# Transposed tokens from the host, rearranged first loads, and a last stretch worked tile by tile

### What is the reference?

```python
q, k = rope(x @ wq), rope(x @ wk); v = x @ wv      # 16, 4 and 4 heads
band = (j <= i) & (j > i - 64)                     # window of 64 keys
allowed = band | ((j < 32) & (j <= i - 64))        # and the first 32 keys
attn = softmax(q @ k.T / sqrt(128) + where(allowed, 0, -inf)) @ v
x1 = layernorm(x + attn @ wo)                      # eps 1e-5
thought = LN(x1)[:, -1] @ agg_w + agg_b            # one row a sequence
for _ in range(4):
    thought = thought + gelu(LN(thought) @ d1_w + d1_b) @ d2_w + d2_b
gate = sigmoid(x1 @ gate_w + gate_b)
out = LN(x1 + gate * (thought @ bc_w + bc_b)) * out_gamma + out_beta
y = layernorm(x1 + out)
```

### What does the change do?

- The host stores the tokens of each chunk transposed as well. They are loaded in two pieces of 320 columns and split into high and low part straight from SBUF; the TensorE transposes are gone.
- First loads: the tokens' first piece and the key weights come first; the second weight part is issued from ScalarE's queue; the identity and the edge mask come later. The low part of the fourth weight part moves from GpSimd to VectorE and an earlier place. The value steps of the first chunk use two banks.
- The first four chunks take the narrow mask in all quads.
- In the last two stages the last four quads go by tile: tile 2 of both, then tile 3 of both. Tile 2's output product is issued between the last quads. In these last two tiles the residual and the gate bias are added on TensorE as a product with the identity and with a row of ones; VectorE's additions for them are gone.
- Behind the last quad the steps of tiles 2 and 3 are interleaved in another order, and two additions of the last final norm go from VectorE to GpSimd.

The core of the diff:

```diff
-PROJECT_LAST = {NCH * GROUPS - 3: {(0, "A"): (1, 1), (0, "B"): (1, 2), (1, "A"): (1, 3), (2, "A"): (2, "K"), (2, "B"): (2, 0), (3, "A"): (2, 1), (3, "B"): (2, 2)},
-                NCH * GROUPS - 2: {(0, "A"): (1, 3)}}
...
+PROJECT_LAST = {NCH * GROUPS - 4: {(0, "A"): (1, 1), (0, "B"): (1, 2), (1, "A"): (1, 3), (2, "A"): (2, "K"), (3, "A"): (2, 0), (3, "B"): (2, 1)},
+                NCH * GROUPS - 3: {(0, "A"): (1, 2), (0, "B"): (1, 3), (1, "A"): (2, "K"), (1, "B"): (2, 0), (2, "A"): (2, 1), (2, "B"): (2, 2), (3, "A"): (2, 3)},
+                NCH * GROUPS - 2: {}}
...
-for m in (0, 2):
-    for stage in (NCH * GROUPS - 2, NCH * GROUPS - 1):
-        WHERE += [(stage, m), (stage, m + 1)]
+WHERE += [(stage, m) for stage in (NCH * GROUPS - 2, NCH * GROUPS - 1) for m in (0, 1)]
+WHERE += [(stage, m) for m in (2, 3) for stage in (NCH * GROUPS - 2, NCH * GROUPS - 1)]
+CROSSED = NCH * 8 - 2
...
-OWN_LAST = {(12, "B"): ["OT0"], (13, "A"): ["OP0"], (13, "C"): ["BN0"], (14, "B"): ["NM0"], (15, "A"): ["X1T0"], (15, "B"): ["G0"]}
+OWN_LAST = {(12, "B"): ["OT0"], (13, "A"): ["OP0"], (13, "B"): ["BN0"], (14, "A"): ["NM0"], (14, "B"): ["X1T0", "ET"], (14, "C"): ["EP"], (15, "A"): ["G0", "EB"]}
...
+def part_of(name, n):
+
+    return slice(0 if n < BARE_CHUNK else EXT, KSPLIT) if name == "XT0" else slice(KSPLIT, XW)
...
+        turn_banks, y_banks, x1_banks, z_banks = (pj[0], s_ps[0]), (pj[1], s_ps[1]), (pj[0], pt_ps[1]), (pt_ps[0], pj[1])
...
-                    sp.wait_ge(misc_done, turned_of(n - 1) + 1)
-                if part == 0:
-                    sp.dma_start(x_in[0:EXT, 0, :], x_steps[n, 0:EXT, :]).then_inc(x_loaded, 16)
-                else:
-                    rows = x_steps[n, EXT + (part - 1) * 2 * P:EXT + part * 2 * P, :]
-                    sp.dma_start(x_in[:, 2 * part - 1:2 * part + 1, :], rows.rearrange("(t p) d -> p t d", p=P)).then_inc(x_loaded, 16)
+                    sp.wait_ge(x_split, 2 * n)
+                cols = slice(0, KSPLIT) if part == 0 else slice(KSPLIT, XW)
+                sp.dma_start(x_in[:, :, cols], xt_steps[n, :, :, cols]).then_inc(x_loaded[part], 16)
...
-            sp.dma_start(id_f[:], ident_f).then_inc(id_loaded, 16)
-            for part in (1, 2, 0):
-                load_x(0, part)
+            load_x(0, 0)
             sp.dma_start(stage_w[:, :, 0:P], w_all[:, :, 0:P]).then_inc(wk_loaded, 16)
+            load_x(0, 1)
             load_w(0)
             sp.dma_start(rope_sb[:], rope[0]).then_inc(rope_loaded, 16)
             sp.dma_start(id_bf[:], ident_bf).then_inc(c_loaded, 16)
             sp.dma_start(std_sb[:], mask_std).then_inc(c_loaded, 16)
-            sp.dma_start(edge_sb[:], mask_edge[0]).then_inc(edge_loaded, 16)
-            swap(0, "K")
-            swap(0, "E")
-            load_w(1)
-            for what in range(REP):
+            sp.dma_start(id_f[:], ident_f).then_inc(id_loaded, 16)
+            for what in PJOBS:
                 swap(0, what)
...
-                if m == 0:
+                if m == 0 and it >= NSTORE:
                     if g == 0:
-                        pe.wait_ge(edge_loaded, 16 if it < NSTORE else 32)
+                        pe.wait_ge(edge_loaded, 16)
                     last = mm(bank[:, :], id_bf[:], edge_sb[:], start=False, stop=True)
...
-                elif name in ("XT0", "XT1", "XTE"):
-                    if name == "XT0":
-                        pe.wait_ge(x_loaded, 16 * pieces_before(arg + 1))
-                    if name == "XTE":
-                        for k in range(KT):
-                            last = nc.tensor.transpose(misc[:, k * EXT:(k + 1) * EXT], x_in[0:EXT, 0, k * P:(k + 1) * P], id_f[0:EXT, 0:EXT])
-                    else:
-                        k = int(name[2])
-                        for t in range(TILES):
-                            last = nc.tensor.transpose(misc[:, t * P:(t + 1) * P], x_in[:, 1 + t, k * P:(k + 1) * P], id_f[:])
...
+            def turn(src, t, bank):
+                for k in range(KT):
+                    last = nc.tensor.transpose(bank[:, k * P:(k + 1) * P], src[:, t, k * P:(k + 1) * P], id_f[:])
+                last.then_inc(e_turned, 1)
+
+            def product(w, t, bank):
+
+                o = bank[:, 0:D]
+                if w == 0:
+                    if t == 2:
+                        pe.wait_ge(res_loaded, NCH * 32)
+                    mm(o, id_f[:], y[:, t, :], start=True, stop=False)
+                else:
+                    mm(o, v_lin[0:1, 0, DV:VW].broadcast_to([1, P]), v128[0:1, 0, :], start=True, stop=False)
+                pe.wait_ge(e_low, {(0, 2): 1, (1, 2): 2, (0, 3): 3, (1, 3): 4}[w, t])
+                for k in range(KT):
+                    for n, (a, b) in enumerate(((t_hi, og_hi), (t_hi, og_lo), (t_lo, og_hi))):
+                        last = mm(o, a[:, t - 2, k, :], b[:, w, k, :], start=False, stop=(k == KT - 1 and n == 2))
+                last.then_inc(e_done, 1)
...
+                            if name == "ET":
+                                pe.wait_ge(o_ready, NCH * 8 - 1)
+                                pe.wait_ge(rope_mul, first_job(NCH * GROUPS))
+                                turn(o_sb, 2, turn_banks[0])
+                            if name == "EP":
+                                product(0, 2, y_banks[0])
...
-            for t in (2, 3):
-                turn(o_sb, t, pj[t % 2])
-            for t in (2, 3):
-                pe.wait_ge(e_low, t - 1)
-                product(0, t, s_ps[t % 2])
-            for t in (2, 3):
-                pe.wait_ge(e_x1, t - 1)
-                turn(x1, t, pt_ps[t % 2])
-            for t in (2, 3):
-                pe.wait_ge(e_low, t + 1)
-                product(1, t, pj[t % 2])
+            turn(o_sb, 3, turn_banks[1])
+            product(1, 2, z_banks[0])
+            product(0, 3, y_banks[1])
+            pe.wait_ge(e_x1, 2)
+            turn(x1, 3, x1_banks[1])
+            product(1, 3, z_banks[1])
...
+                if pair < CROSSED:
+                    dst = o_sb[:, m:m + 2, g * REP * DV:(g + 1) * REP * DV].rearrange("p q (h d) -> p q h d", d=DV)
+                else:
+                    dst = o_sb[:, m, g * REP * DV:(g + 2) * REP * DV].rearrange("p (q h d) -> p q h d", q=2, d=DV)
...
-                elif name in ("XT0", "XT1", "XTE"):
-                    dve.wait_ge(xhi_ready, turns_before(arg) + ("XT0", "XT1", "XTE").index(name) + 1)
-                    x = arg % 2
-                    if name == "XTE":
-                        dst, hi, src = x_lo[:, x, :, 0:EXT], x_hi[:, x, :, 0:EXT], misc[:, 0:KT * EXT].rearrange("p (k n) -> p k n", k=KT)
-                    else:
-                        k = int(name[2])
-                        dst, hi, src = x_lo[:, x, k, EXT:], x_hi[:, x, k, EXT:], misc[:, :]
-                    v.tensor_tensor(dst, src, hi.bitcast(f32), ALU.subtract).then_inc(misc_read, 1)
+                elif name in ("XT0", "XT1"):
+                    dve.wait_ge(xhi_ready, 2 * arg + int(name[2]) + 1)
+                    x, cols = arg % 2, part_of(name, arg)
+                    v.tensor_tensor(x_lo[:, x, :, cols], x_in[:, :, cols], x_hi[:, x, :, cols].bitcast(f32), ALU.subtract).then_inc(x_split, 1)
...
             low_part(0)
             for what in PJOBS:
                 rotate(0, what)
-            for name, arg, idx in STEP["first"][3:]:
-                step(name, arg, idx, "first")
+                if what == 0:
+                    low_values()
+            for (name, arg, idx), bank in zip(STEP["first"][2:], (misc, s_ps[1])):
+                step(name, arg, idx, bank)
             low_part(1)
...
-                        if it == 0 and (q, place) == (1, "C"):
-                            low_part(2)
+                        if it == 0 and (q, place) in ((1, "C"), (3, "B")):
+                            low_part(2 if q == 1 else 3)
+            dve.wait_ge(f_sum, 2 * 6 + 2)
+            dve.wait_ge(f_beta, 2 * 6 + 2)
+            norm(0, 2, x1, y_banks[0][:, 0:D]).then_inc(e_x1, 1)
...
-            for t in (2, 3):
-                low(t - 1, t, pj[t % 2])
-            final("FA0", "tail", *E7)
-            for t in (2, 3):
-                dve.wait_ge(e_done, t - 1)
-                link(v.tensor_tensor(y[:, t, :], s_ps[t % 2][:, 0:D], y[:, t, :], ALU.add))
-                known(0, t, y)
-            for t in (2, 3):
-                if t == 2:
-                    dve.wait_ge(f_sum, 2 * 6 + 2)
-                    dve.wait_ge(f_beta, 2 * 6 + 2)
-                norm(0, t, x1, y).then_inc(e_x1, 1)
-            for t in (2, 3):
-                low(t + 1, t, pt_ps[t % 2])
-            final("FB0", "tail", *E7)
-            for t in (2, 3):
-                dve.wait_ge(e_done, t + 1)
-                v.tensor_tensor(z[:, t, :], pj[t % 2][:, 0:D], gate_b, ALU.add).then_inc(e_z, 1)
+            low(2, x1, 2, x1_banks[0])
+            final("FA0", *E7)
+            low(3, o_sb, 3, turn_banks[1])
+            gated(2)
```

(199 more changed lines are left out.)

138 lines of the change are left out of this document (50 added, 88 removed), and 2 rows, old and new, of the table FINAL_LAST.

### What does the profiler show before the change?

How to read it: one execution, slowest core, us unless ns; L and a number is a source line. 1 busy time by engine, 2 the same in 40 slices (tenths; PEclk the granted TensorE clock), 3 DMA queues, 4 the chain that set the end, 5 groups by cost and what they waited for, 6 DMA issues and landing times.

```text
span 689.0 us, 13418 instructions
## 1 busy us (share of the span) xinstructions
PE 606.9 (88%) x4640; PEld 485.0 (70%) x4640; DVE 501.7 (73%) x968; ACT 384.4 (56%) x965; POOL 346.1 (50%) x461
## 2 busy tenths in 40 slices
PE   5697999999999999999999988999797999995650
PEld 5575788888888888877766656787576777774540
DVE  4475667776786778666877777678597878996756
ACT  2244555665565556654555656475647576666721
POOL 1354344433453445424532333367768576898733
PEclk9898999999999999999999999999999999998965
DMA  5654456555633362537233263234823345442000
GB/s 162 164 146 115 132 142 144 134 156 143 142 93 104 94 148 68 139 98 171 62 94 93 68 152 70 47 86 100 179 61 93 93 104 138 119 111 78 31 31 30
DMA packets 73200, 74.74 MB, mean 108 GB/s; under 512 B 29351, under 2 KB 52138, under 8 KB 73134
## 3 DMA queue, kind: packets, MB, share of 16 engines
q1 hardware_dynamic: 73134, 73.90, 42.7%
HBM read 23.52 MB, written 7.61 MB: 45 GB/s over the span
## 4 chain that ended last, share of the span: by engine, by line
PE 63%; DVE 16%; issue 6%; POOL 5%; ACT 5%; DMA 4%; SPq 1%; ACTq 0%; DVEq 0%; POOLq 0%
PE pj L506 25%; PE s_ps L539 12%; PE misc L506 6%; PE pt_ps L555 6%; DVE rope_p L708 5%; PE pv_ps L570 4%; DMA rope_s<-rope_p 3%; POOL q_sb L1177 2%; PE misc L616 2%; DVE neg_max L712 2%; DVE fstats L729 1%; ACT prob L1011 1%; ACT d_w L1035 1%; PE s_ps L547 1%; PE misc L588 1%
## 5 line engine op out<-in xcount | busy, mean ns | idle before, releaser
L1177 POOL TENSOR_TENSOR q_sb<-rope_p,rope_s 128x512 f32<-128x512 f32 x124 | 162.0, 1308 | 203.6 <-DMA rope_s<-rope_p 130.5
L708 DVE TENSOR_TENSOR rope_p<-pj,rope_sb 128x1024 f32<-128x1024 f32 (+1 forms) x176 | 200.7, 1140 | 79.4 <-PE pj L506 71.8
L1011 ACT ACTIVATE prob<-s_ps,neg_max 128x128 f32<-128x128 f32 x512 | 146.3, 372 | 50.9 <-DVE neg_max L712 50.3
L506 PE MATMUL pj<-x_hi,w_hi 128*128 128x512 f32 (+1 forms) x352 | 150.3, 427 | 7.7 <-POOL w_lo L1240 4.7
L1019 ACT COPY prob_t<-pt_ps 128x512 f32<-128x512 f32 x128 | 75.0, 586 | 135.8 <-PE pt_ps L555 135.1
L539 PE MATMUL s_ps<-k_sb,q_sb 128*128 128x128 f32 x992 | 136.1, 281 | 6.4 <-issue 4.2
L506 PE MATMUL pj<-x_lo,w_hi 128*128 128x512 f32 (+1 forms) x352 | 135.2, 384 | 0.0
L506 PE MATMUL pj<-x_hi,w_lo 128*128 128x512 f32 (+1 forms) x352 | 134.7, 383 | 0.0
L539 PEld LDWEIGHTS s_ps<-k_sb,q_sb 128*128 128x128 f32 x992 | 124.4, 194 | 13.3 <-issue 7.7
L712 DVE TENSOR_REDUCE neg_max<-s_ps 128x4 f32<-128x512 f32 x128 | 87.0, 680 | 18.5 <-PE s_ps L544 13.3
L506 PEld LDWEIGHTS pj<-x_hi,w_hi 128*128 128x128 f32 x352 | 68.3, 194 | 27.4 <-issue 10.8
(11 more groups left out here) (165 smaller groups left out, 854.0 us busy)
## 6 DMA issues: line engine op xcount, KB each, us to landing
rope_s<-rope_p SPq DMA_DIRECT2D x288, 128.0 KB, 2.3
v_sb<-v_dram SPq DMA_DIRECT2D x32, 136.0 KB, 3.2
x_in<-x_steps SPq DMA_DIRECT2D x16, 256.0 KB, 3.0
y<-x_steps SPq DMA_DIRECT2D x16, 256.0 KB, 2.9
out<-d_w SPq DMA_DIRECT2D x15, 256.0 KB, 2.5
rope_s<-rope_p SPq DMA_DIRECT2D x32, 80.0 KB, 2.1
rope_s<-rope_p SPq DMA_DIRECT2D x32, 72.0 KB, 2.1
d_w<-d_t SPq DMA_DIRECT2D x8, 256.0 KB
```

Of the source, the lines that this page charges most:

```text
L506: last = mm(o, w(a, k), x(b, k), start=(k == 0 and n == 0), stop=(k == KT - 1 and n == 2))
L708: v.tensor_tensor(rope_p[:, job % RB, :, 0:n], bank[:, None, 0:n].broadcast_to([P, 2, n]), rope_sb[:, :, lo:hi], ALU.mult).then_inc(rope_m ...
L1011: last = sc.activation(prob[:, quad % 2, u, :], s_ps[quad % 2][:, u * KEYS:(u + 1) * KEYS], ACT.Exp, bias=neg_max[:, quad % 4, u:u + 1], s ...
L1177: gp.tensor_tensor(dst, c, s, ALU.add).then_inc(rope_add, 1)
```

### What were the times without the change?

| | |
|---|---|
| time, median of 3 | 695.11 us (694.86 to 695.81) |
| profiled execution | 690.83 us, span 689.0 us, granted TensorE clock 0.962 |
| TensorE busy (matmul) | 606.9 us, 88% of the span |
| VectorE, ScalarE, GpSimd busy | 501.7, 384.4, 346.1 us |
| chain that ended last | TensorE 63%, VectorE 16%, issue 6%, GpSimd 5%, ScalarE 5%, DMA 4% |

### What was expected?

TensorE was taken to bound the middle, a serial chain the start and the end. The terms 2.5 + 1.5 + 2.5 + 6 + 5.5 = 18 us off 695.11 gave 677 us, between 669 and 686.

### Did it help?

The edit saved 2.5% of the run time.

| | before | after |
|---|---|---|
| time, median | 694.99 us | 676.88 us (676.12 to 680.83) |
| ratio after / before | | 0.9752, 95% interval 0.9718 to 0.9786 |
| profiled execution, span | 690.83 us, 689.0 us | 680.83 us, 679.0 us |
| granted TensorE clock | 0.962 | 0.961 |

The change takes off 17.2 us by the ratio (14.9 to 19.6 us).

The account below looks back on a forecast made before the run.

Parts of the forecast that it names:

- Start, tokens first: Start, before the first projection: tokens already turned and loaded first leave one copy and one subtraction; 2 to 3 us saved.
- Start, the second weight part between the swaps: Start, 20 to 30 us: swaps queue behind a large weight load; moving that load gives perhaps 1 to 2 us.
- The low part of the fourth weights on GpSimd: Start: it holds the chain for 2.85 us on GpSimd; earlier and on VectorE it should vanish, 2.5 us.
- Middle, fewer transposes and narrower masks: Middle chunks: TensorE time of transposes and wide masks goes, saved whole where TensorE sets the pace; 6 us together.
- End, tile 2 ahead of tile 3 and shorter products: End: tile 2 ahead, six matmuls instead of twelve, two additions gone; 5 to 6 us less, partly lost to last quads.
- The other side, 697 us: End: last quads wait for tile 2's steps, additions on GpSimd lengthen the end beyond the gains; 697 us, slower 0.04.

### Why the total came out as predicted, and which terms did not

The main cause: about 13 of the 17.2 us come from the first 70 us of the program, where three waits of the start became shorter or went. Two of them were priced by runs of their own. Taking the low part of the fourth weights on VectorE, earlier, instead of on GpSimd was worth 5.8 us alone (ratio 0.9916), and undoing it in the changed kernel cost 6.3 us by the ratios. Issuing the second weight part from another queue than the swaps was worth 4.9 us alone (ratio 0.9929). The tokens that come already transposed, and first, bring the first quad's row maximum from 30.5 us, in the trace where only that weight part had moved, to 28.1 to 28.4 us in three traces with all of the change: 2.1 to 2.4 us, read from traces and not run alone. The new last stretch was worth 3.2 us alone (ratio 0.9954). Together that is about 16 us. The intervals of the single runs are some 2 us each way, so by subtraction the middle is known to some 4 us only; that it gave little or nothing is read from the traces.

The forecast of 677 us met the measured 676.88 us with terms that erred both ways: two were too small by 6.7 us together, two too large by some 8 us. That the sum fits this well is luck.

- **Start, tokens first: 2 to 3 us. Right as far as traces show.** The first projection began 2.9 us earlier (6.38 instead of 9.29 us) and the first quad 2.1 to 2.4 us.
- **Start, the second weight part between the swaps: 1 to 2 us. Too small.** Moving it to another queue was worth 4.9 us. The step priced the idle stretch of 20 to 30 us only. The same backlog also delays the swaps of the next stage, behind the value loads and the third weight part: in one trace of the old order GpSimd waited 12.4 us for the first of them, in another 8.4 us, and quads 0 to 2 took 17.5 instead of 11.7 us. How often the long wait comes is inferred from the spread of the times.
- **The low part of the fourth weights on GpSimd: 2.5 us. Too small.** Moving it was worth 5.8 us. The step took the 2.85 us that the subtraction holds of the chain. TensorE stood 4.69 us for it, and then did the same work in 6.13 instead of 3.49 us, busy throughout, at a granted clock of 0.52 instead of 1.00: quad 7 followed quad 6 by 11.24 us, without the wait by 3.64 us. With the subtraction put back on GpSimd both came again, a wait of 4.81 us and a clock of 0.50 behind it. No run has the wait without the lower clock, so their shares are read from the traces.
- **Middle, fewer transposes and narrower masks: 6 us. Wrong.** The two traces with the change's middle took 473.0 and 470.6 us from quad 16 to quad 112, four with the old one 470.5 to 472.4 us. TensorE's work did fall, by 1.54 us in the second chunk, and came back as 1.35 us of idleness. The failed step is that TensorE time is saved whole where TensorE is busy throughout. At quad 8 VectorE waits 1.97 us for ScalarE's high part of the tokens, as it did before (1.95 us), and then takes 0.76 to 1.90 us for its own subtraction; the next exponentials are late, and TensorE, which before had the transposes to do, waits 1.36 us. With that split one place earlier in six of the chunks the kernel took 672.35 us, 6.3 us less by the ratios, and TensorE was busy for all 70.15 us of the second chunk. So the predicted gain exists in the first four chunks (quads 7 to 64 in 247.4 us, against 255.4 to 255.9 in the four old traces), and other engines held it back; from quad 64 to quad 112 no trace shows any (253.7 to 256.0 us with the transposes, 256.1 to 256.6 without).
- **End, tile 2 ahead of tile 3 and shorter products: 5 to 6 us. Too large.** Alone the new last stretch was worth 3.2 us (1.2 to 5.3). Behind the last row maximum 6.3 us are gone (36.5 to 30.2 us in the traces before and after), but that row maximum comes 5.9 us later behind the one before it (9.2 instead of 3.3 us). Ahead of the last scores TensorE now has the transposes of the first two tiles, for which it waits 2.21 us, and tile 2's transposes and product, for which it waits another 0.52 us; no run took these apart. 1.8 us come back over the quads in front. The forecast had named the dense last quads and given them too little. The row of 0.43 us that it gave for the additions that go is the gate's multiplication, which stays; the additions take 0.39 to 0.42 us each, so the size holds.
- **The other side, 697 us,** with the last quads held by tile 2's steps and the end lengthened by additions moved to GpSimd, came true in kind only: both are there and take most of the end's gain, no more.

### What carries over to other kernels?

Price a wait by how long the engine stands for it and by the clock at which that engine then goes on (here 4.69 us, and 2.6 us more behind it), not by the duration of the instruction it waits for. Work taken from a busy engine is saved only if the next wait of that engine ends earlier too: look at what the removed work stood in front of, and move that producer up along with it. In a queue, a large load in front of small transfers that a chain needs is a cost of the chain, and one that can differ between executions (waits of 8.4 and 12.4 us in two traces here).

### What did the runs show of the hardware?

VectorE's subtraction with both operands in SBUF is held while GpSimd adds. With 576 columns it took 0.76 us at the start with GpSimd idle, and 1.90 us when a GpSimd addition of 1.29 us had begun 0.01 us before it (about 1.29 and then its own time). At the end of the program a sum of 256 columns took 1.37 us beside a GpSimd addition, and 0.39 us in the other tile without one (timelines of after):

```profile
667.39 1.39 POOL L1239 TENSOR_TENSOR d_w<-d_w 128x512 f32<-128x512 f32 x1
```
```profile
667.69 1.37 DVE L915 TENSOR_TENSOR d_w<-d_w,x 128x256 f32<-128x256 f32 x1
```

That addition is one of the two that the change gave to GpSimd, and this sum lies on the chain that ended last. Before the change the tokens' subtraction read PSUM and SBUF and took at most 0.69 us in every chunk, beside a GpSimd addition too (timelines of before):

```profile
148.61 1.29 POOL L1177 TENSOR_TENSOR q_sb<-rope_p,rope_s 128x512 f32<-128x512 f32 x1 [2.58 <-issue]
```
```profile
148.78 0.69 DVE L777 TENSOR_TENSOR x_lo<-misc,x_hi 128x512 fp32r<-128x512 f32 x1 [1.95 <-ACT x_hi L1060]
```

The Trainium skill, "SBUF — State Buffer", section "SBUF: two separate sides", says that a VectorE instruction with two SBUF inputs and a GpSimd instruction that reads SBUF exclude each other for a whole instruction. These traces agree where GpSimd came first, at 1.90 beside 0.76 us.
